# A weight-merging linear layer: the last two weight tiles loaded and multiplied by halves of their columns, and the output stored in other parts

**Trace summary.** How to read it: one execution, slowest core, us unless ns; L and a number is a source line. 1 busy time by engine, 2 the same in 40 slices (tenths; PEclk the granted TensorE clock), 3 DMA queues, 4 the chain that set the end, 5 groups by cost and what they waited for, 6 DMA issues and landing times.

```text
span 374.4 us, 3386 instructions
## 1 busy us (share of the span) xinstructions
PE 318.0 (85%) x1404; PEld 150.0 (40%) x1404; DVE 286.3 (76%) x111; ACT 78.2 (21%) x114; POOL 30.2 (8%) x30
## 2 busy tenths in 40 slices
PE   0980195599969996899959999999999999989996
PEld 0870192144424442344324443444433333333463
DVE  1104999598968799697959899999998989889701
ACT  1682000211122111302221112311212122121211
POOL 1000000004000300011000411000202020100000
PEclk9997555599999999899969999999999999999999
DMA  8999999999999999999999999999999999999995
GB/s 313 434 431 425 427 431 429 422 428 435 424 425 431 425 426 425 435 422 422 429 432 418 429 427 420 419 422 422 421 418 422 422 420 424 418 421 420 417 416 169
DMA packets 18601, 155.54 MB, mean 415 GB/s; under 512 B 1753, under 2 KB 3929, under 8 KB 6618
## 3 DMA queue, kind: packets, MB, share of 16 engines
q1 hardware_dynamic: 18288, 154.67, 98.7%
q10 hardware_dynamic: 298, 0.66, 0.4%
HBM read 146.94 MB, written 8.39 MB: 415 GB/s over the span
## 4 chain that ended last, share of the span: by engine, by line
DMA 59%; DVE 30%; PE 7%; issue 1%; POOL 1%; SPq 1%; DVEq 0%; ACT 0%; ACTq 0%
DMA ring<-_itok_Bx4096x_dram 56%; DVE y L360 14%; DVE ring L377 14%; PE acc L608 4%; DMA ring<-in_L_cond_weight_dram 3%; PE turn L449 2%; DVE y L355 1%; PE turn L516 1%; POOL ring L298 0%; SPq L240 0%; POOL ring L304 0%; SPq L246 0%; PE acc L595 0%; PE acc L499 0%; ACT wgt L732 0%
## 5 line engine op out<-in xcount | busy, mean ns | idle before, releaser
L360 DVE SCALAR_TENSOR_TENSOR y<-ring,coef_f,y 128x4096 f32<-128x4096 int32 x35 | 157.0, 4484 | 18.1 <-DMA ring<-_itok_Bx4096x_dram 17.4
L545 PE MATMUL acc<-xT,WT 128*128 128x512 f32 x320 | 140.3, 594 | 2.5 <-ACT WT L651 2.5
L377 DVE SCALAR_TENSOR_TENSOR ring<-ring,coef_f 128x2048 f32<-128x2048 int32 x47 | 110.5, 2354 | 9.3 <-DMA ring<-_itok_Bx4096x_dram 5.0
L545 PEld LDWEIGHTS acc<-xT,WT 128*128 128x128 f32 x320 | 59.6, 190 | 74.0 <-issue 74.0
L574 PE MATMUL acc<-xT,wgt 128*64 128x512 f32 x192 | 42.3, 595 | 0.3 <-ACT wgt L676 0.3
L659 ACT ACTIVATE yT<-acc,b_col 128x512 f32<-128x512 f32 x20 | 13.7, 687 | 127.1 <-PE acc L466 95.4
L355 DVE TENSOR_SCALAR y<-ring,coef_f 128x4096 f32<-128x4096 int32 x5 | 11.8, 2353 | 27.5 <-DMA ring<-_itok_Bx4096x_dram 14.5
L449 PE MATMUL turn<-y,fold 128*32 128x512 f32 x80 | 14.5, 860 | 19.1 <-DVE y L360 19.1
L296 POOL TENSOR_TENSOR wgt<-wgt,ident 128x128 f32<-128x128 f32 x5 | 15.0, 3000 | 193.7 <-DMA wgt<-in_L_cond_weight_dram 193.7
L574 PE MATMUL acc<-xT,WT 128*64 128x512 f32 x128 | 28.1, 594 | 0.0
L413 PE MATMUL turn<-ident,y 128*128 128x128 f32 x128 | 17.3, 293 | 10.7 <-DMA y<-in_x_dram 9.7
(11 more groups left out here) (71 smaller groups left out, 159.5 us busy)
## 6 DMA issues: line engine op xcount, KB each, us to landing
ring<-_itok_Bx4096x_dram SPq DMA_DIRECT2D x40, 2048.0 KB, 15.1
ring<-_itok_Bx4096x_dram SPq DMA_DIRECT2D x48, 1024.0 KB, 10.1
y<-in_x_dram SPq DMA_DIRECT2D x4, 2048.0 KB, 15.6
out_dram<-y SPq DMA_DIRECT2D x1, 7168.0 KB, 25.2
wgt<-in_L_cond_weight_dram SPq DMA_DIRECT2D x4, 512.0 KB, 15.7
ring<-in_L_cond_weight_dram SPq DMA_DIRECT2D x6, 256.0 KB, 10.1
out_dram<-y SPq DMA_DIRECT2D x4, 256.0 KB, 2.9
wgt<-in_L_cond_weight_dram ACTq DMA_DIRECT2D x1, 512.0 KB, 12.8
```

The source lines that it names most:

```text
L360: nc.vector.scalar_tensor_tensor(out=block_W, in0=parted(big_tile(t)), scalar=coef_f[:, i:i + 1], in1=block_W, op0=ALU.mult, op1=ALU.add). ...
L377: nc.vector.scalar_tensor_tensor(out=part, in0=small_tile(s), scalar=coef_f[:, i:i + 1], in1=part if i else stage[:, :], op0=ALU.mult, op1 ...
L545: mm = nc.tensor.matmul(acc[:, q, :], block_WT()[:, k, :], xT[:, k, q * BANK:(q + 1) * BANK], start=(k == 0), stop=(k == KT - 1))
```

**Old kernel.**

| what | before |
|---|---|
| time, median of 3 runs | 376.2 us (376.17 to 376.32) |
| time of the profiled execution | 376.25 us |
| its span | 374.4 us |
| TensorE (PE) busy | 318.0 us (85%) |
| VectorE (DVE) busy | 286.3 us (76%) |
| ScalarE (ACT) busy | 78.2 us (21%) |
| DMA, mean over the span | 415 GB/s, 155.54 MB |

**Task.**

```python
# x (32, 64, 1024) f32; wq (32, 1024, 1024) int32 in 0..63; weight (1024, 1024) f32
dW = jnp.einsum('i,ijk->jk', scale * wscale, wq.astype(f32)) + jnp.dot(scale, wzp.astype(f32))
W = weight + dW
db = jnp.einsum('i,ij->j', scale * bscale, bq.astype(f32)) + jnp.dot(scale, bzp.astype(f32))
b = bias + db
x = x + jnp.einsum('bsi,oi->bso', x, W) + b
```

**Modification.** The last two of the 48 small tiles (SPLIT = 2) are loaded as column halves: first both tiles' first halves, then both tiles' second halves, each half as two DMAs. VectorE handles them in that order, and for each half TensorE adds the seven-tile sum and the scaled eighth tile. TensorE's order in the last unit is another: the second half is added and turned between parts of the products of banks 0 and 1. The one large store and four small ones become seven: token quarter 2 first, then quarters 3 and 1 after the last result of the unit before, all columns of quarter 0 after its bank, and then the last 64, 128 and 64 columns of quarters 1, 2 and 3.

```diff
--- before.py
+++ after.py
@@ -16,6 +16,7 @@
 H = P // 2
 V = 6
 LATE = 4
+SPLIT = 2
 BANK = 512
 BIG = 4
 RING = 5
@@ -103,6 +104,8 @@
         w_added = sem("w_added")
         w_folded = sem("w_folded")
         w_turned = sem("w_turned")
+        half_loaded = [sem(f"half_loaded{i}") for i in range(SPLIT)]
+        half_summed = sem("half_summed")
         last_multiplied = sem("last_multiplied")
         half_folded = sem("half_folded")
         half_ready = sem("half_ready")
@@ -167,6 +170,8 @@
 
         BANKS = banks_of(BLOCKS)
         HALVES = halves_of(BLOCKS)
+
+        ADDED_BUT_ONE = HALVES + V - 1
 
 
         first_free = TILES % BIG
@@ -254,7 +259,7 @@
                 sp.dma_start(stage[0:P:F, :], weight[unit_rows(v), :].rearrange("(c r) k -> c (r k)", r=2)
                              ).then_inc(stage_loaded, 16)
 
-            for s in range(V * NF):
+            for s in range(V * NF - SPLIT):
                 v, i = s // NF, s % NF
 
                 sp.wait_ge(summed, TILES + s - RING + 1 if s >= RING else TILES - BIG + 1 + (s + 1) // 2)
@@ -269,13 +274,37 @@
                     load_stage(v + 1)
 
 
+            for h in range(2):
+                for s in range(V * NF - SPLIT, V * NF):
+                    if h == 0:
+                        sp.wait_ge(summed, TILES + s - RING + 1)
+                    rows = wq[s % NF:N:NF, unit_rows(V - 1), :].rearrange("a (c r) k -> r c a k", r=2)
+                    for r in range(2):
+                        sp.dma_start(half_of(small_tile(s), h)[:, r, :],
+                                     rows[r, :, :, h * (IN // 2):(h + 1) * (IN // 2)]
+                                     ).then_inc(half_loaded[s % NF - NF + SPLIT] if h else small_loaded[s % RING], 16)
+
+            def store(q, start, stop):
+                sp.dma_start(out_rows[:, q * QT:(q + 1) * QT, start:stop],
+                             y[:, q * QT:(q + 1) * QT, start:stop]).then_inc(stored, 16)
+
+
             sp.wait_ge(banks_free, BANKS + (V - 2) * PAIRS)
-            sp.dma_start(out_rows[:, :, 0:OUT - P], y[:, :, 0:OUT - P]).then_inc(stored, 16)
-            for q in range(Q):
-                sp.wait_ge(banks_free, BANKS + (V - 1) * PAIRS + q + 1)
-                sp.dma_start(out_rows[:, q * QT:(q + 1) * QT, OUT - P:],
-                             y[:, q * QT:(q + 1) * QT, OUT - P:]).then_inc(stored, 16)
-            sp.wait_ge(stored, 16 * (1 + Q))
+            store(2, 0, OUT - P)
+
+            sp.wait_ge(banks_free, BANKS + (V - 1) * PAIRS)
+            store(3, 0, OUT - H)
+            store(1, 0, OUT - H)
+
+            sp.wait_ge(banks_free, BANKS + (V - 1) * PAIRS + 1)
+            store(0, 0, OUT)
+            sp.wait_ge(banks_free, BANKS + (V - 1) * PAIRS + 2)
+            store(1, OUT - H, OUT)
+            sp.wait_ge(banks_free, BANKS + (V - 1) * PAIRS + 3)
+            store(2, OUT - P, OUT)
+            sp.wait_ge(banks_free, BANKS + (V - 1) * PAIRS + 4)
+            store(3, OUT - H, OUT)
+            sp.wait_ge(stored, 7 * 16)
 
         @block.gpsimd
         def _(pool):
@@ -360,7 +389,7 @@
                     nc.vector.scalar_tensor_tensor(out=block_W, in0=parted(big_tile(t)), scalar=coef_f[:, i:i + 1],
                                                    in1=block_W, op0=ALU.mult, op1=ALU.add).then_inc(summed, 1)
 
-            for s in range(V * NF - 1):
+            for s in range(V * NF - SPLIT):
                 v, i = s // NF, s % NF
                 part = W(v)
                 if i == 0:
@@ -379,16 +408,27 @@
                     in1=part if i else stage[:, :], op0=ALU.mult, op1=ALU.add).then_inc(summed, 1)
 
 
-            s = V * NF - 1
-            dve.wait_ge(w_added, HALVES + V - 1)
-            dve.wait_ge(small_loaded[s % RING], 16 * (s // RING + 1))
             for h in range(2):
-                nc.vector.tensor_scalar(half_of(last_product, h), half_of(small_tile(s), h),
-                                        coef_f[:, NF - 1:NF], None, ALU.mult).then_inc(last_multiplied, 1)
-
-            dve.wait_ge(w_added, HALVES + V + 1)
+                for s in range(V * NF - SPLIT, V * NF):
+                    if h:
+                        dve.wait_ge(half_loaded[s % NF - NF + SPLIT], 2 * 16)
+                    else:
+                        dve.wait_ge(small_loaded[s % RING], 16 * (s // RING + 2))
+                    tile, c = half_of(small_tile(s), h), coef_f[:, s % NF:s % NF + 1]
+                    if s + 1 < V * NF:
+                        part = half_of(W(V - 1), h)
+                        dve.wait_ge(summed, TILES + V * NF - SPLIT)
+                        nc.vector.scalar_tensor_tensor(out=part, in0=tile, scalar=c, in1=part,
+                                                       op0=ALU.mult, op1=ALU.add).then_inc(half_summed, 1)
+                    else:
+
+                        dve.wait_ge(w_added, ADDED_BUT_ONE)
+                        nc.vector.tensor_scalar(half_of(last_product, h), tile, c, None,
+                                                ALU.mult).then_inc(last_multiplied, 1)
+
+            dve.wait_ge(w_added, ADDED_BUT_ONE + 2)
             nc.vector.tensor_scalar(last_folded(1), last_added(1), zp_sum[:, 0:1], None, ALU.add).then_inc(half_folded, 1)
-            dve.wait_ge(w_turned, HALVES + V + 1)
+            dve.wait_ge(w_turned, ADDED_BUT_ONE + 2)
             nc.vector.tensor_copy(last_WT(1), last_w_turned(1)).then_inc(half_ready, 1)
 
             for q in range(Q):
@@ -500,15 +540,12 @@
                                              unit_yT(b)[:, t * P:(t + 1) * P], ident[:, :])
                 mm.then_inc(y_turned, 1)
 
-            def add_last():
-                v = V - 1
-                pe.wait_ge(w_folded, HALVES + v)
-                pe.wait_ge(summed, TILES + V * NF - 1)
-                for s in range(2):
-                    add_half(W(v), s, start=True, stop=False)
-                for s in range(2):
-                    pe.wait_ge(last_multiplied, s + 1)
-                    add_half(last_product, s, start=False, stop=True).then_inc(w_added, 1)
+            def add_last(s):
+                pe.wait_ge(w_folded, ADDED_BUT_ONE)
+                pe.wait_ge(half_summed, s + 1)
+                add_half(W(V - 1), s, start=True, stop=False)
+                pe.wait_ge(last_multiplied, s + 1)
+                add_half(last_product, s, start=False, stop=True).then_inc(w_added, 1)
 
             def add_half(of, s, start, stop):
                 for j in range(4):
@@ -517,16 +554,15 @@
                                           rows[:, j // 2, 2 * s:2 * s + 2, :], start=start, stop=stop)
                 return mm
 
-            def turn_last():
-                for s in range(2):
-                    if s == 0:
-                        pe.wait_ge(w_folded, HALVES + V)
-                    else:
-                        pe.wait_ge(half_folded, 1)
-                    for m in range(2):
-                        mm = nc.tensor.transpose(turn[:, 2 + (V - 1 + s) % 2, m * P:(m + 1) * P],
-                                                 last_folded(s)[:, m * P:(m + 1) * P], ident[:, :])
-                    mm.then_inc(w_turned, 1)
+            def turn_last(s):
+                if s == 0:
+                    pe.wait_ge(w_folded, ADDED_BUT_ONE + 1)
+                else:
+                    pe.wait_ge(half_folded, 1)
+                for m in range(2):
+                    mm = nc.tensor.transpose(turn[:, 2 + (V - 1 + s) % 2, m * P:(m + 1) * P],
+                                             last_folded(s)[:, m * P:(m + 1) * P], ident[:, :])
+                mm.then_inc(w_turned, 1)
 
             add_wgt(0)
             add_block(0)
@@ -584,10 +620,19 @@
                     turn_back(v, 1)
                 else:
 
-                    add_last()
                     turn_back(v, 0)
-                    turn_last()
+                    add_last(0)
                     turn_back(v, 1)
+                    turn_last(0)
+
+            def last_product_part(q, start, stop):
+                for k in range(start, stop):
+                    for h in range(2):
+                        at = q * BANK + h * (BANK // 2)
+                        mm = nc.tensor.matmul(acc[h * H:(h + 1) * H, last_bank(q), 0:BANK // 2],
+                                              unit_WT(V - 1)[:, k, :], xT[:, k, at:at + BANK // 2],
+                                              start=(k == 0), stop=(k == KT - 1))
+                return mm
 
             def back(q):
                 pe.wait_ge(yT_ready, BANKS + (V - 1) * PAIRS + q + 1)
@@ -596,21 +641,24 @@
                                              last_yT(q)[:, t * P:(t + 1) * P], ident[:, :])
                 mm.then_inc(y_turned, 1)
 
-            pe.wait_ge(WT_ready, HALVES + V)
-            for q in range(Q):
-
-                pe.wait_ge(banks_free, BANKS + (V - 3 if q < PAIRS else V - 2) * PAIRS + q % PAIRS + 1)
-                for k in range(KT):
```

(34 more changed lines are left out.)

**Effect.** The kernel needs nearly the same time, 0.17% more.

| what | before | after |
|---|---|---|
| time, median of 22 runs | 376.0 us (375.87 to 376.32) | 376.68 us (376.47 to 377.09) |
| ratio | | 1.0017, 95% interval 1.0012 to 1.0023 |
| time of the profiled execution | 376.25 us | 376.88 us |
| its span | 374.4 us | 375.1 us |
| TensorE (PE) busy | 318.0 us | 319.0 us |

The change costs a little: 0.17%, with an interval that is clear of zero and reaches 0.23%. Of the 0.7 us between the two spans, all but 0.13 us arises in the last 25 us. The first view is the chain that ended last, of the kernel before, from the last full tile to the last copy: start us, us, what.

The account below looks back on a forecast made before the run. The prediction took TensorE to set the end in the last unit, with the stores taking its gain back. It summed -0.3 us on TensorE and +0.5 us on the stores to +0.2 us and predicted 376.4 us, range 375.4 to 377.4.

Parts of the forecast that it names:

- the 0.2% that it held likeliest: Whole kernel: a time within 0.2% of the kernel before, chance 0.52.
- the side that it leaned to: Whole kernel: slower by over 0.2% had chance 0.30, faster by over 0.2% had 0.18.
- -0.3 us on TensorE: TensorE's last unit: 1.03 us of waits removed less 0.7 us of new idle time, end 0.3 us earlier at best.
- +0.5 us on the stores: End of the kernel: held-back stores add 0.5 us, the last store landing at 374.2 to 375 instead of 374.4.
- a backlog: Stores after about 355.7: 3.9 MB, then 2.1 MB of quarter 0, keep the queues busy with three small stores behind.
- three waits counted as 1.03 us: TensorE's last unit: waits of 0.28, 0.26 and 0.49 us on VectorE's last tiles, which the change takes away.
- the work itself stays: TensorE's last unit: the same adds, turns and products, only in another order.
- The wait for the copy: Start of TensorE's last products: a serial chain of add, ScalarE fold, turn and copy leaves 0.7 us idle.
- the DMA queues would idle for 3 us near 355: Stores: 1.8 MB is through at about 353.5, the next are issued near 355.7, so queues idle about 3 us.
- about 372: Stores near the end: the 2.1 MB of quarter 0 last until about 372 us.
- the last one: End of the kernel: three small stores behind quarter 0, the last landing at 374.2 to 375 instead of 374.4.
- 3.9 MB at 409 GB/s: Stores issued near 355.7 after the copies of the unit before: 3.9 MB last until about 367 us.

**Why the prediction was right on the time and wrong on the parts.**

The prediction said 376.4 us with a range of 375.4 to 377.4; the time came out at 376.68 against 376.0 before, 0.17% slower, within the 0.2% that it held likeliest and on the side that it leaned to. Its sum had two terms, -0.3 us on TensorE, from waits that the change would remove, and +0.5 us on the stores, from a backlog. Both were of the wrong sign: TensorE's last unit got 0.92 us longer and the end behind it 0.35 us shorter. That the errors, 1.2 us and 0.85 us, nearly cancelled was luck.

**The main cause.** TensorE's new order in the last unit makes its path longer. From the end of the product of the unit before to the last copy it takes 21.37 us instead of 20.45, +0.92 us. Put alone into the kernel before, with full-tile loads and old stores, the order gave 377.14 us against 376.07. Behind the last copy the change is 0.35 us shorter, where the last store is 128 KB instead of 256 KB; of this 0.24 us go when the old stores are put back alone, and the changed kernel then took 376.99 us.

**Where the 0.92 us come from.** The chain that ended last gives them piece by piece, after less before: the wait ahead of the first add, -0.28; the adds, 2.00 instead of 2.14, -0.14; the two turns back of the unit before, 1.18 instead of 1.03, +0.15; the turns of the two halves, 0.45 + 0.37 instead of 0.46 for both together, +0.36; the wait for ScalarE's copy of half 0, +0.46; the products of banks 0 and 1, 1.08 + 1.01 + 5.33 in three pieces instead of 7.06 in one, +0.36. The sum is +0.91. With the add of half 1 moved in front of the products, so that it fills the wait and joins two pieces, the time fell by 0.7 us (376.99 to 376.28, old stores in both), as much as the chain says: 0.45 for the wait and 0.21 for the cut. The other pieces are read from the chain alone; no run removed them one by one.

**The step that failed on TensorE: three waits counted as 1.03 us.** The prediction took the idle times of 0.28, 0.26 and 0.49 us as time that TensorE would win. The last two stand in rows of weight loads (PEld), and there the row of the matmuls shows no gap. The chain, which counts matmuls, has the adds at 1.50 + 0.64 us before and 1.00 + 1.00 after, so the two waits of 0.75 us were worth 0.14, and the three together 0.42 instead of 1.03. The Trainium skill, in "TensorE: Matmul & The Clock Gate", section "Step-by-step: what each phase is for", says that TensorE pulls a weight load ahead of matmuls in flight; by that rule an idle weight loader is not an idle TensorE, and the trace agrees, 0.14 us against 0.75. With only the half loads in the kernel before, the first wait was gone and the other two stayed (0.47 and 0.51 us in the rows of weight loads), and the time was 376.02 us against 376.07.

**The term that was left out: each cut costs.** The prediction said that the work itself stays and is only put in another order. That was true of the instructions and not of their time. The same 64 matmuls took 7.06 us in one piece, 7.21 in two and 7.42 in three, and four transposes took 0.46 us together and 0.82 in two pairs. Why a cut costs was not tried. The Trainium skill says, in the same section of the same page, that the drain of one matmul is hidden only by the one that follows; no run here shows the drain itself.

**The wait for the copy was right in kind.** The prediction gave 0.7 us to the wait for ScalarE's copy and it measured 0.46. With what the chain shows, TensorE's term would have been 0.42 us won, 0.46 us lost to the copy and 0.87 us to the cuts, +0.91 instead of -0.3.

**The stores: the mechanism was right, and hidden.** The prediction said that the DMA queues would idle for 3 us near 355 and that a backlog would then delay the last store. In the changed kernel they moved 87 GB/s from 353 to 356, and the 2 MB of quarter 0 landed at 371.65, where "about 372" was forecast. Its working is rougher than this: 3.9 MB at 409 GB/s from 356.5 on last until 366.1 and not 367, and the 2.1 MB behind them until 371.2. The step that failed is the last one: TensorE's last copy, by the prediction's own sum 0.3 us earlier than 371.42, came at 372.47, after the backlog, so what lies behind it was 0.35 us shorter instead of 0.5 us or so longer. With only the stores changed, where TensorE is on time (last copy at 371.34), 3.96 us lay behind the last copy instead of 2.98, and the time was 377.26 us, +1.19: alone, the stores cost more than the prediction gave them.

**Two costs that don't add.** The order alone costs 1.07 us and the stores alone 1.19 us, and with the half loads, which alone change nothing, they cost 0.68 us together. The last store has to wait both for TensorE's last copy and for what the DMA queues still hold. Where quarter 0 landed 0.8 us before the last copy (the whole change), the last 128 KB took 2.2 us; 0.1 us before it (the change with the add of half 1 moved early), 2.7 us; 0.8 us after it (the stores alone), 3.5 us. When TensorE's path was made 0.70 us shorter with the new stores kept, the time over that of the kernel before fell by only 0.12 us, from 0.68 to 0.56.

**What the half loads were worth.** They let TensorE begin half 0 without a wait, but TensorE had the product of the unit before to finish until 351 in any case, and the full tiles were ready by then but for 0.28 us. There was almost nothing to overlap.

**What to carry to other kernels.**

Read what a wait is worth from the chain of matmuls and not from the idle time of the weight loads: here 0.75 us of the one was 0.14 us of the other. Splitting work in halves pays only where the engine behind it would otherwise wait for the whole. Every cut in a stream of matmuls can have a price, here 0.15 and 0.21 us for the two cuts of the product and 0.36 us for the turns done in two pairs, so a short step that another engine must answer should be followed by work that fills the wait, as the early add did for 0.7 us. Before transfers are held back to make the last one small, add up when the queues run empty and when the rest is through, and test each part of a change alone, since one part can hide what another costs.

**What the runs showed of the hardware that was not expected.**

- Four 128-column transposes in a row took 0.46 us, two took 0.45 or 0.37: nearly the price of the four.
- A last store of 128 KB in rows of 256 bytes landed 2.2 us after its issue and one of 256 KB in rows of 512 bytes 2.5 us after it. In both cases no backlog was left, only a store of 256 KB issued 0.7 us ahead. Half the bytes saved about 0.3 us.
- While the column halves were loaded in 2 KB pieces, from 343 to 349 us, the DMA engines moved 382 GB/s where full tiles had 419, and yet VectorE ended its last tile at 352.67 instead of 352.71.
